# A layer of windowed causal attention and routed experts: another order of SyncE's transfers, and constant products ahead of the first projection

**Profiler page.** The page is one execution under the profiler, slowest core; times in us unless marked ns, Lnnn a source line. Parts: engine busy times, 40 slices in busy tenths (PEclk is TensorE's granted clock), DMA queues, the critical chain, the costliest instruction groups (busy, mean ns, idle before and its releaser), DMA issues.

```text
span 1121.1 us, 24687 instructions
## 1 busy us (share of the span) xinstructions
PE 997.3 (89%) x8524; PEld 573.8 (51%) x8524; DVE 820.7 (73%) x1824; ACT 623.1 (56%) x1418; POOL 461.5 (41%) x679
## 2 busy tenths in 40 slices
PE   7799998888978999998799898997899976999993
PEld 3454443334533355655465445564564555787662
DVE  6488887677788677778876798778876659456583
ACT  4335776667645665765456575754466654444322
POOL 7653211133305822321265756220465763336251
PEclk9999999899988999999999999999999988999998
DMA  5754257513302254544164775451375765999541
GB/s 182 247 191 147 80 204 263 166 48 101 95 15 82 110 105 94 140 106 86 52 127 153 161 152 141 106 122 48 90 185 124 197 143 129 194 197 236 173 149 38
DMA packets 216662, 150.73 MB, mean 134 GB/s; under 512 B 134608, under 2 KB 192720, under 8 KB 216544
## 3 DMA queue, kind: packets, MB, share of 16 engines
q1 hardware_dynamic: 204160, 116.63, 41.4%
q0 software_dynamic: 10752, 29.37, 8.3%
q10 hardware_dynamic: 1632, 3.15, 0.9%
HBM read 52.46 MB, written 70.29 MB: 109 GB/s over the span
## 4 chain that ended last, share of the span: by engine, by line
PE 57%; DVE 21%; POOL 5%; issue 5%; ACT 4%; DMA 4%; SPq 3%; DVEq 0%; ACTq 0%; POOLq 0%
PE bank L836 13%; PE bank L658 10%; PE bank L628 9%; PE bank L641 8%; DVE a_mx L1378 6%; PE bank L849 4%; PE bank L688 3%; DVE e_R L1672 3%; PE bank L792 2%; PE bank L631 2%; PE bank L742 1%; PE bank L692 1%; PE bank L861 1%; POOL a_pool L1179 1%; ACT e_R L1294 1%
## 5 line engine op out<-in xcount | busy, mean ns | idle before, releaser
L1378 DVE TENSOR_REDUCE a_mx<-bank 128x1 f32<-128x512 f32 (+3 forms) x720 | 422.1, 620 | 154.3 <-PE bank L631 98.5
L1240 ACT ACTIVATE a_PT<-bank 128x512 f32<-128x512 f32 (+4 forms) x832 | 374.7, 496 | 188.5 <-PE bank L641 185.4
L641 PE MATMUL bank<-a_QS,a_KS 113*128 113x512 f16 (+4 forms) x832 | 273.6, 336 | 22.0 <-DVE a_mx L1378 14.8
L628 PE MATMUL bank<-a_KS,a_QS 112*128 112x512 f16 (+4 forms) x832 | 262.4, 336 | 18.4 <-DVE a_mx L1378 13.8
L1129 POOL TENSOR_SCALAR_AFFINE_SELECT a_PT<-a_PT 128x256 f32<-128x256 f32 (+1 forms) x288 | 109.7, 387 | 334.1 <-ACT a_PT L1240 333.4
L658 PE MATMUL bank<-a_PT,a_VG 128*17 128x512 f32 (+4 forms) x1664 | 183.6, 514 | 4.3 <-POOL a_PT L1129 4.1
L1171 POOL DMA_INDIRECT rows<-e_XR,e_slot x112 | 111.9, 1000 | 110.6 <-DVEq L1530 82.4
L1179 POOL DMA_INDIRECT a_pool<-outs,e_slot x112 | 111.0, 991 | 82.8 <-DMA outs<-e_ys 33.7
L628 PEld LDWEIGHTS bank<-a_KS,a_QS 112*128 112x128 f16 x832 | 80.3, 99 | 123.1 <-ACT a_PT L1240 53.1
L641 PEld LDWEIGHTS bank<-a_QS,a_KS 113*128 113x128 f16 x832 | 81.4, 99 | 96.5 <-DVE a_mx L1378 36.8
L1324 ACT ACTIVATE e_tq<-bank 128x256 f32<-128x256 f32 x116 | 44.4, 384 | 140.4 <-PE bank L836 140.4
(11 more groups left out here) (176 smaller groups left out, 1313.5 us busy)
## 6 DMA issues: line engine op xcount, KB each, us to landing
outs<-e_ys SPq DMA_DIRECT2D x88, 256.0 KB
rows<-a_pool SPq DMA_DIRECT2D x48, 256.0 KB, 3.2
q_dram<-p_qk SPq DMA_DIRECT2D x16, 256.0 KB, 2.8
k_dram<-p_qk SPq DMA_DIRECT2D x16, 256.0 KB, 3.4
v_dram<-p_vs SPq DMA_DIRECT2D x8, 512.0 KB, 5.7
a_QS<-q_dram SPq DMA_DIRECT2D x64, 64.0 KB
a_KS<-k_dram SPq DMA_DIRECT2D x64, 64.0 KB
a_VG<-v_dram SPq DMA_DIRECT2D x16, 256.0 KB, 4.3
```

Of the source, the lines that this page charges most:

```text
L628: mm = pe.matmul(ps[:, at:at + hi - lo], QS[p][0:MR, t // NT, h, t % NT * P:t % NT * P + P], KS[p][0:MR, piece, h % 2, 0:hi - lo], start=T ...
L641: pe.matmul(ps[:, 0:(qc + 1) * CH - q0], KS[p][0:MR + 1, kt // NT, h % 2, kt % NT * P:kt % NT * P + P], QS[p][0:MR + 1, qc, h, q0 - qc * C ...
L1240: act.activation(PT[(G + i) % 2][:, h, 0:w], bank("ST", G, i, h)[:, 0:w], ACT.Exp)\
L1378: dve.tensor_reduce(mx[:, piece, t // NT, heads[0]:heads[0] + n, t % NT], bank("S", G, u)[:, 0:n * w].rearrange("p (h k) -> p h k", h=n), ...
```

**Timings so far.**

- time before, median of 3 runs: 1127.61 us (1120.54 to 1128.66)
- profiled execution, its time: 1122.94 us
- profiled execution, its span: 1121.1 us
- mean granted TensorE clock: 0.968
- TensorE matmul busy: 997.3 us, 89%
- VectorE busy: 820.7 us, 73%
- ScalarE busy: 623.1 us, 56%
- GpSimd busy: 461.5 us, 41%

**Reference program.**

```python
qkv = x @ in_proj_w.T + in_proj_b                # x: 4 x 1024 x 256
scores = einsum('bhqd,bhkd->bhqk', q * 16**-0.5, k)
# key j is seen by query i when j <= i, or |j - i| <= 64
attn = softmax(where(seen, scores, NEG))
x1 = layernorm(x + einsum('bhqk,bhkd->bhqd', attn, v) @ out_proj_w.T + out_proj_b)
s = sigmoid(x1 @ router_weight.T)                # 16 experts, 4 groups; the 2 best groups stay
w = normalised scores of the 4 best of s + e_bias, times 2.5
routed = sum over those 4 of w_e * (silu(x1 @ gate_e.T) * (x1 @ up_e.T)) @ down_e.T
shared = (silu(x1 @ sh_gate.T) * (x1 @ sh_up.T)) @ sh_down.T
out = layernorm(x1 + routed + shared)
```

**Modification.** WARM = 14 products of constants are issued on TensorE before its wait for the first weights, into bank 0, and nobody reads them. The projections wait for xl only at the products that read it. On SyncE, the stores of chunk 2 move between the two halves of `stack` for round 0, and four loads of constants move from behind chunk 2's stores to behind chunk 5's. In the rounds, `load_v` moves from half slot 4 to 7 and `raw` from half slots 2, 10 and 18 to 6, 14 and 22; ScalarE's and VectorE's parts of `raw` move with it. The 48 fills, one per half slot from half slot 8 of round 1 on without a break, now stand at half slots 9 to 24 of rounds 1, 2 and 3. `put_max` is at half slots 5 and 21 in both, `stack` at 19 and at the next round's 0.

```diff
--- before.py
+++ after.py
@@ -156,16 +156,16 @@
             sp[s0 + 2 * FIRST + 1].append(("stack", G + 2, 0))
             sp[s0 + 2 * NSL].append(("stack", G + 2, 1))
         if G + 1 < NR:
-            sp[s0 + 4].append(("load_v", G + 1))
+            sp[s0 + 7].append(("load_v", G + 1))
 
     for n in range(NX):
-        at = 2 * (n // 3 * NSL + 4 * (n % 3) + 1)
+        at = 2 * (n // 3 * NSL + 4 * (n % 3) + 3)
         sp[at].append(("raw", n))
         act[at + 6].append(("split_hi", n))
         dve[at + 8].append(("split_lo", n))
     dve[2 * NSL].append(("zero",))
     for n in range(UNITS_B):
-        sp[2 * NSL + 8 + n].append(("fill_rows", n))
+        sp[2 * NSL * (1 + n // 16) + 9 + n % 16].append(("fill_rows", n))
 
     span, tail = 2 * NSL * NG, 2 * ATT
 
@@ -294,6 +294,7 @@
     return pe, act, dve, pool, sp, end, order, gu_at
 
 
+WARM = 14
 RPARTS = 5
 LEFT = 0
 SPACE = 2
@@ -675,12 +676,14 @@
 
             def project(c):
                 p = c % 2
-                on.wait_ge(pre["x_split"], c + 1)
+                on.wait_ge(pre["x_hi"], c + 1)
                 for m in range(NM):
                     ps = take("project", "proj", c, m)
                     for half in range(1 if m < 4 else 2):
                         n = 0
                         for w, xx in ((winh, xh[p]), (winh, xl[p]), (winl, xh[p])):
+                            if xx is xl[p]:
+                                on.wait_ge(pre["x_split"], c + 1)
                             if w is winl:
                                 on.wait_ge(pre["w_lo"], KD)
                             for kk in range(KD):
@@ -863,9 +866,12 @@
                                                stop=(z == NSH - 1 and i == 2))
                     mm.then_inc(f["ysh_ready"], 1)
 
+            pe.wait_ge(s["tri_done"], 2)
+            for n in range(WARM):
+                pe.matmul(banks[0][:].rearrange("p (n k) -> p n k", k=P), idb[:],
+                          tri[:].unsqueeze(1).to_broadcast([P, CH // P, P]), start=True, stop=True)
             pe.wait_ge(pre["w_hi"], KD)
             pe.wait_ge(pre["ident_done"], 1)
-            pe.wait_ge(s["tri_done"], 2)
             for c in range(NC):
                 project(c)
             pe.wait_ge(f["consts"], 4)
@@ -1045,12 +1051,8 @@
                 sp.wait_ge(qk_written[p], 64)
             sp.wait_ge(s["stack_const"], 4)
             stack(0, 0)
+            project(2)
             stack(0, 1)
-            project(2)
-            sp.dma_start(wo[:], woutT.rearrange("(k p) n -> p k n", p=P)).then_inc(f["w_loaded"], 16)
-            sp.dma_start(rwf[:], rwT.rearrange("(k p) n -> p k n", p=P)).then_inc(f["w_loaded"], 16)
-            sp.dma_start(bo[:], bout.partition_broadcast(P)).then_inc(f["w_loaded"], 16)
-            sp.dma_start(eb[:], ebias.partition_broadcast(P)).then_inc(f["w_loaded"], 16)
             project(3)
             for p in range(2):
                 sp.wait_ge(v_written[p], 16)
@@ -1059,7 +1061,12 @@
             stack(1, 0)
             project(4)
             stack(1, 1)
-            for c in range(5, MAX_AT[0] + 1):
+            project(5)
+            sp.dma_start(wo[:], woutT.rearrange("(k p) n -> p k n", p=P)).then_inc(f["w_loaded"], 16)
+            sp.dma_start(rwf[:], rwT.rearrange("(k p) n -> p k n", p=P)).then_inc(f["w_loaded"], 16)
+            sp.dma_start(bo[:], bout.partition_broadcast(P)).then_inc(f["w_loaded"], 16)
+            sp.dma_start(eb[:], ebias.partition_broadcast(P)).then_inc(f["w_loaded"], 16)
+            for c in range(6, MAX_AT[0] + 1):
                 project(c)
             put_max(0, 0)
             for c in range(MAX_AT[0] + 1, NC):
```

**Predicted.** TensorE was taken to bound the kernel (997.3 us busy of 1121.1), waiting on late transfers in SyncE's queue. Start 2, chunk 4 8 and rounds 2 and 3 7 make 17 us off 1127.6: 1110 us, range 1101 to 1121.

**Outcome.** Run time went down by 1.6%.

The changed kernel took 1104.11 us (median of 4 runs, 1103.76 to 1106.51), beside 1124.07 us for the kernel before (1118.88 to 1128.66, 4 runs). The ratio is 0.9842, with a 95% interval of 0.9811 to 0.9873. The profiled execution took 1103.76 us, with a span of 1102.0 us against 1121.1, at a mean granted clock of 0.970 against 0.968. Estimated from those means, the reduced clock cost 1121.1 x 0.032 = 35.9 us before and 1102.0 x 0.030 = 33.1 us after, 2.8 of the 19.1 us. TensorE was idle for 1121.1 - 997.3 = 123.8 us before and 1102.0 - 994.0 = 108.0 us after, so 15.8 us are idle time that is gone.

The account below looks back on a forecast made before the run.

Parts of the forecast that it names:

- The sum: Whole kernel: 17 us should mostly reach the end, 1127.6 - 17 = 1110.6, say 1110 us.
- The start: Chunk 0's projections: constants' products fill TensorE while cold, twelve cold products give back 2.6 us; counted -2 us.
- Chunk 4: Chunk 2's stores, behind eight loads, issued 4.5 us earlier; TensorE's waits and half clock shrink, 8 of 9.4 us.
- Rounds 2 and 3: Second half's row of maxima stands behind stack loads only; TensorE's idles of 3.31 and 2.49 us shrink, 7 of 9 us.
- The counterforce: Rounds 1 to 3: 16 fills each delay the next round's first maxima, new stalls with half clock, 1135 us; slower 0.05.

**Why the prediction was right, and where a term was not.**

**The sum.** The forecast was 1110 us, 17 us off 1127.6. The ratio 0.9842 makes that 17.8 us off. The main cause is the order of transfers in rounds 1 to 3, which lets SyncE issue the row of maxima as soon as the maxima are done and not 2.2 to 4.4 us later (TensorE had waited 3.31 and 2.49 us for it): with it alone the kernel took 1111.24 us, ratio 0.9899 (0.9853 to 0.9946), 11.4 us. Second is the order of stores beside the projections, alone 1115.11 us, ratio 0.9926 (0.9900 to 0.9951), 8.3 us. The products of constants, with the later wait for xl, gave 1122.96 us, ratio 0.9999 (0.9977 to 1.0021). The product of the three is 0.9825, inside the interval of the whole change, so the parts add up within the noise. That the sum came so close is in part luck: the start was counted 2 us too high, the rounds about 4 too low, and 3.3 us of what the profile had gained by round 15 were lost behind it.

**The start, 2 us expected: the term that missed.** The forecast let the 14 products of constants be the slow ones in place of the first 12 real ones, and took the 2 us through to the end. Its 0.43 us for a cold product, which is one at the slow pace of the start, and the 0.21 by which that is longer, are in TensorE's timeline of the kernel before:

```profile
10.01 1.06 PE L688 MATMUL bank<-p_xh,p_winl 128*128 128x512 f16 x2
10.87 1.06 PE L688 MATMUL bank<-p_xh,p_winh 128*128 128x512 f16 x2
...
15.01 0.59 PE L688 MATMUL bank<-p_xh,p_winh 128*128 128x512 f16 x2
...
15.88 0.59 PE L688 MATMUL bank<-p_xh,p_winl 128*128 128x512 f16 x2
```

The slow pairs start 0.85 us apart (10.01, 10.87, 11.72), 0.43 for one product; from 15.01 on the pairs start 0.43 apart (15.01, 15.45, 15.88), 0.22 for one. The six pairs (12 products) that start from 8.35 to 12.57 took 1.01 to 1.06 us. The granted clock of that stretch is shown as 1.00, so "slow clock" and "cold" stand for these durations alone. That products of constants would do as well as real ones was the author's assumption, and it held: they fill TensorE from 1.98 us (to 6.8, not the 8.0 forecast: 14 took 4.82 us and not 6, so not all were slow), the first real pair takes 0.60 us and not 1.01, the wait for winl takes 1.08 us, and chunk 1 starts at 16.9 instead of 18.9 us. Of these 2.0 us the later wait for xl gives 0.8: the first projection starts at 7.58 instead of 8.35. The wrong step was that this reaches the end. TensorE only came sooner to its wait in chunk 4, which ends with VectorE's casts, and these wait for chunk 2's stores. It shows best beside the new order of stores: without the products of constants that wait was gone, with them it is 1.23 us, and chunk 5 starts at 53.4 instead of 53.6, round 0 at 86.0 instead of 85.8. With this part alone the wait grew from 5.80 to 6.44 us and 1.4 us were left at chunk 5, which is no more than kernels with the same projections differ by (60.5 to 61.9); the end showed nothing, with an interval of about 2.5 us either way. The later wait for xl was not tried by itself. A gain ahead of a wait that another engine ends is worth only what that other chain gains; the forecast added the two as if they stood apart.

**Chunk 4, 8 us expected.** The stores of chunk 2 behind eight stack loads instead of sixteen: alone, this brought chunk 5 forward by 8.1 us and round 0 by 7.8. SyncE issued in the program's order: chunk 2's stores, which GpSimd had finished at 35.6, were issued from 41.97 on before, right behind the sixteenth load (41.52 + 0.41), and in the whole change from 36.38 on, right behind the eighth (35.88 + 0.45). In that kernel TensorE's wait of 5.80 us in chunk 4 shrank to 1.23 and the half clock behind it went (1.00 granted from 46 to 58 us), as forecast; the second wait, 0.96 us, was counted as won too and stayed, at 1.15. The stores landed at 45.5 us, inside the 43 to 46 given. Moving the four constants cost nothing visible; it was not tried by itself.

**Rounds 2 and 3, 7 us expected: right in kind, too small.** The forecast was that TensorE waits for the row of maxima of a round's second half (`put_max`) because it stands behind stack loads, weight loads (`raw`), the V load and the fills (256 KB of zeros each) in SyncE's queue. The waits of 3.31 and 2.49 us are gone, and so is the half clock behind the second (0.50 granted from 212.7 to 216.0 before, 1.00 from 196 to 206 after). From round 2 to round 4 the kernel took 72.1 us instead of 82.4, 10.3 less, and 0.7 came in round 1. The forecast counted two waits and their clock at 9 us and took 2 off for what would be lost. Not counted were a third wait for the row, 0.56 us at the start of round 3, and VectorE's part of `raw`, the split of the weights: at 0.95 us it stood among the maxima that free TensorE's banks and cost 0.66 us of waiting in round 1, where TensorE waited for no transfer.

The wait for the row can be added up. Wherever TensorE waited for it in the middle of a round, it had come to the products that read it 4.7 us after the maxima were done. So its wait is the time from the maxima to SyncE's issue of the row, plus the row's landing, less 4.7 us:

| kernel | round | issued after the maxima, us | landing, us | wait, us |
|---|---|---|---|---|
| before | 2 | 4.4 | 3.6 | 3.31 |
| before | 3 | 2.2 | 5.0 | 2.49 |
| only the fills moved | 2 | 0.9 | 3.3 | none |
| only the fills moved | 3 | 0.1 | 3.8 | none |
| only raw and V loads moved | 2 | 2.2 | 3.8 | 1.34 |
| only raw and V loads moved | 3 | 2.0 | 5.7 | 3.10 |
| fills moved, 8 KB transfers in their old places | 2 | 4.0 | 2.7 | 1.97 |
| fills moved, 8 KB transfers in their old places | 3 | 4.1 | 3.1 | 2.54 |
| only the new places in the rounds | 3 | 0.02 | 2.7 | none |
| the whole change | 3 | 0.03 | 3.2 | none |

So the lateness had two parts. The place in the queue is enough for a wait: 4.0 us of late issue made one of 1.97 us although the landing was short. The landing is enough only at its worst: by the sum above a landing of 5.7 us, issued at once, would leave 1.0 us (an estimate; no kernel had that alone). By the same sum, also an estimate, both waits of the kernel before would have been below 0.4 us with the row issued at once. Moving the fills alone ended both waits and gave 0.9934 (0.9904 to 0.9964).

What made a landing long is not told by the fills ahead alone. Over 12 such rows, with the raw and V loads alone moved, the landing took 1.7 us at the least, and 5.71 us behind four fills, but 3.77 us in round 2 behind five that were issued from 165.18 to 168.70, just ahead of it. In the changed kernel the row of round 3 took 3.24 us, and the last fill ahead of it had been issued 6.8 us earlier.

**The counterforce** of the forecast, new waits at the next round's first maxima because the fills now crowd half slots 9 to 24, did not come in the changed kernel: there is no wait of TensorE for that row from 120 to 260 us. It is real, though: with 48 small transfers more in the queue, waits of 1.95 and 3.67 us stood at the starts of rounds 2 and 3, where none and 0.56 us were before; with the fills alone at the new places there was one of 0.35 us.

**What is left open.** Between rounds 4 and 6 the changed kernel gained 3.1 us more, and behind round 15 it lost 3.3. The granted clock goes the same way in both (round 5: 0.89 over 63.1 us against 0.87 over 66.7; behind round 15: 0.93 against 0.95), but in round 5 it makes, by an estimate from these clocks, only 1.7 us of the 3.6 gained there, and why it fell in other places was not tested. Behind round 15 the kernels took between 260.2 and 265.3 us, so part of the differences between whole times comes from there.

**What to carry to other kernels.**

The row that TensorE waited for was late by the number of transfers ahead of it in SyncE's queue (0.43 us each in the median for 8 KB, 0.51 for 256 KB) and by its own landing (2.7 and 3.1 us with 8 KB transfers in the fills' old places, 3.6 and 5.0 with the fills of 256 KB there); look for long back-to-back stretches of the issuing engine in front of it, and put bulk work behind it. Add gains of different stages only after asking whether a wait between them is ended by another chain: 2 us won ahead of such a wait left 0.2 us at the next chunk here, and nothing measurable at the end. And when a job is moved in a static order, its parts on the other engines move with it: here VectorE's split was worth 0.7 us of round 1 by itself.

**What the runs showed of the hardware.**

An 8 KB transfer took SyncE about as long to issue as one of 256 KB: 0.90 us for two beside 0.91 us for two; in the median of 48 each, 0.43 us beside 0.51 in the kernel before. Either could take longer: two fills took 2.35 us at 165.2 us in the kernel before, and one small transfer 2.09 us. Fewer bytes at the old places shortened the queue little: with 8 KB transfers there, the row was issued 6.8 us (round 2) and 4.8 us (round 3) after the end of the stack loads, where it had been 7.5 and 5.2, and the kernel took 1129.49 us beside 1123.08.

The same wait did not always cost the same clock. Before, 3.31 us of waiting at 176 us left the next 512-column product at 0.39 us, while 2.49 us at 212 us were followed by one of 0.61. With the stores' order alone the product took 0.61 us after 2.94 us of waiting and 0.39 after 2.25. The granted clock agrees where it was read: 0.50 behind the waits of 2.49 and 2.94 us, 1.00 behind those of 3.31 and 2.25. So in these rounds the length of the wait did not tell which clock followed.

At the start, pairs of 512-column products took 1.06 us although the granted clock of that stretch is shown as 1.00; only their durations show the slow start. The time since the start did not end it: before, pairs still took 1.06 us at 12.57, and after the 14 products of constants (4.82 us) the first real pair, at 7.58, took 0.60.
